# Two nested layernorms computed from one set of statistics, and another order of the work where a Macaron layer passes from its first FFN into attention

## The edit

The outer norm gives (x - m) * (v + e)^-0.5, whose mean is 0 and whose variance is v / (v + e). The inner norm of it is therefore (x - m) * (v(1 + e) + e^2)^-0.5. The kernel after computes statistics once for each sequence and phase, and one power over eight columns gives both factors. In front of an FFN both results are made from `x_res` (`norm_once`, `norm_twice`); in front of attention only the twice normed one. That leaves 12 passes of statistics instead of 24.

The rest is order. The rows of constants are loaded through ScalarE's queue, and x of sequences 1 and 3 comes behind the first expert. ScalarE makes the first twice-normed sequence. `front_add` works in halves. At the entry both transposes, of sequences 0 and 2, lie between the last experts, and k and q are projected before the last dense layer; its output is transposed back, and its residual added, inside step 0, as are all four first V tiles. The attention norms of sequences 1 and 3 take steps 1, 2 and 5, 6; for FFN 2 sequence 0 takes steps 11 to 13, sequence 2 steps 27 to 29, and sequence 1 comes after the last step, in FFN 2.

```diff
+    NORM_STEPS = {}
+    for at, phase, b, stages in ((1, 1, 1, (0, 2)), (5, 1, 3, (0, 2)),
+                                 (NP + 3, 2, 0, (0, 1, 2)), (3 * NP + 3, 2, 2, (0, 1, 2))):
+        for i, stage in enumerate(stages):
+            NORM_STEPS[at + i] = (norm_of(phase, b), b, stage)
...
-            for b in (0, 2, 1, 3):
+            def load_x(b):
                 sp.dma_start(x_res[:, b * TB:(b + 1) * TB, :], x_dram[:, b * TB:(b + 1) * TB, :]).then_inc(x_in[b], 16)
...
-            sp.dma_start(wattn[:], attn_w).then_inc(wdense_in, 16)
-            sp.dma_start(wnext[:], next_w).then_inc(wdense_in, 16)
+            load_x(0)
+            load_x(2)
+            sp.dma_start(wattn[:], attn_w).then_inc(wattn_in, 16)
             def load_expert(f, e):
...
-            for e in range(NW):
+            load_expert(0, 0)
+            load_x(1)
+            load_x(3)
+            for e in range(1, NW):
...
-                rstd(n, n % 2)
+                pool.tensor_tensor(st_rstd[:, n % NSLOT, cols], st_var[:, n % NSLOT, cols], half_pow[:, cols],
+                                   ALU.pow).then_inc(rstd_ready, 1)
+            for n in range(4):
+                rstd(n)
...
                         if e + 1 < TB * k + TB:
                             hidden(e + 1)
+                        if f == 0 and e in (E - 3, E - 2):
+                            act.wait_ge(xin_ready, e - (E - 3) + 1)
+                            high(0 if e == E - 3 else 2)
                         if f == 0 and e == E - 1:
-                            act.wait_ge(xin_ready, 1)
-                            high(0)
+                            qk_high(1, k_hi, 0, C_BK, banks[5])
                         output(e)
...
                 def last_gelu(k):
                     if f == 0 and k == 1:
-                        qk_high(1, k_hi, 0, C_BK, banks[4])
+                        qk_high(2, q_hi, 0, C_BQ, banks[6])
...
                 last_gelu(1)
                 if f == 0:
-                    qk_high(2, q_hi, 0, C_BQ, banks[5])
                     load_table(ACT.Exp)
-                    act.wait_ge(xin_ready, 2)
-                    high(2)
...
+                act.dma_start(const_rows[at:at + src.shape[0], :], src).then_inc(rows_in, 16)
...
+            act.wait_ge(x_in[0], 16)
+            act.wait_ge(shift_ready, 1)
+            for t in range(TB):
+                act.activation(x_norm2[:, t, :], x_res[:, t, :], ACT.Identity, scale=st_rstd[:, 0, TB + t:TB + t + 1],
+                               bias=shift[:, t:t + 1]).then_inc(first_twice, 1)
             act.wait_ge(consts_T, 1)
             act.copy(consts[:], banks[7][:, 0:NCONST]).then_inc(consts_ready, 1)
...
+                if g == 0:
+                    qk_high(g * 2 + 3, k_hi, par, C_BK + nxt, K_BANK)
+                    qk_high(g * 2 + 4, q_hi, par, C_BQ + nxt, Q_BANK)
                 exp_chunk(g, p, 6)
                 exp_chunk(g, p, 7)
-                if g < G - 1:
+                if 0 < g < G - 1:
...
+            def norm_stats(n, b):
+                slot = n % NSLOT
                 for t in range(TB):
-                    dve.bn_stats(stats[:, par, t, :], tile(src, b, t)).then_inc(stats_done, 1)
+                    dve.bn_stats(stats[:, slot, t, :], tile(x_res, b, t)).then_inc(stats_done, 1)
...
-                    dve.bn_aggr(mean_var[:, par, t, :], stats[:, par, t, :]).then_inc(aggr_done, 1)
+                    dve.bn_aggr(mean_var[:, slot, t, :], stats[:, slot, t, :]).then_inc(aggr_done, 1)
                 dve.wait_ge(aggr_done, n * TB + TB)
...
+                if NORMS[n][0] != 1:
+                    dve.tensor_scalar(st_var[:, slot, 0:TB], mean_var[:, slot, :, 1], EPS, None, ALU.add)
+                dve.tensor_scalar(st_var[:, slot, TB:2 * TB], mean_var[:, slot, :, 1], 1.0 + EPS, EPS * EPS,
+                                  ALU.mult, ALU.add).then_inc(var_ready, 1)
...
+            def norm_once(n, b):
+                slot = n % NSLOT
                 dve.wait_ge(rstd_ready, n + 1)
                 for t in range(TB):
...
+                    dve.tensor_scalar(tile(x_norm, b, t), tile(x_res, b, t), mean_var[:, slot, t, 0:1],
+                                      st_rstd[:, slot, t:t + 1], ALU.subtract, ALU.mult).then_inc(normed_once, 1)
+            def norm_twice(n, b):
+                slot = n % NSLOT
+                dve.wait_ge(rstd_ready, n + 1)
+                for t in range(TB):
+                    dve.tensor_scalar(tile(x_norm2, b, t), tile(x_res, b, t), mean_var[:, slot, t, 0:1],
+                                      st_rstd[:, slot, TB + t:TB + t + 1], ALU.subtract, ALU.mult
+                                      ).then_inc(normed_twice, 1)
...
-                for j, b in enumerate(PAIRS_OF_SEQUENCES[k]):
-                    dve.wait_ge(attn_full, 4 * f + 2 * k + j + 1)
-                    dve.wait_ge(x0T_ready, 4 * f + 2 * k + j + 1)
-                    dve.tensor_tensor(x0T[:, b, :], N_BANK[j][:], x0T[:, b, :], ALU.add).then_inc(xattn_ready, 1)
+                for half in range(2):
+                    cols = slice(half * 2 * P, half * 2 * P + 2 * P)
+                    for j, b in enumerate(PAIRS_OF_SEQUENCES[k]):
+                        dve.wait_ge(attn_full, 4 * f + 2 * k + j + 1)
+                        dve.wait_ge(x0T_ready, 4 * f + 2 * k + j + 1)
+                        dve.tensor_tensor(x0T[:, b, cols], N_BANK[j][:, cols], x0T[:, b, cols], ALU.add
+                                          ).then_inc(xattn_ready, 1)
...
-            norm_pair(0, (0, 2))
+            dve.wait_ge(x_in[0], 16)
+            norm_stats(0, 0)
+            dve.wait_ge(x_in[2], 16)
+            norm_stats(1, 2)
+            dve.wait_ge(rstd_ready, 1)
+            dve.scalar_tensor_tensor(shift[:], mean_var[:, 0, :, 0], -1.0, st_rstd[:, 0, TB:2 * TB], ALU.mult, ALU.mult
+                                     ).then_inc(shift_ready, 1)
+            norm_once(0, 0)
+            norm_once(1, 2)
+            norm_twice(1, 2)
             dve.wait_ge(consts_ready, 1)
             front(0, 0)
             front_add(0, 0)
-            norm_pair(4, (1, 3))
+            dve.wait_ge(x_in[1], 16)
+            norm_stats(2, 1)
+            dve.wait_ge(x_in[3], 16)
+            norm_stats(3, 3)
+            norm_once(2, 1)
+            norm_once(3, 3)
+            norm_twice(2, 1)
+            norm_twice(3, 3)
             front(0, 1)
             front_add(0, 1)
             residual(0, 0)
             dve.wait_ge(resid_done, 2)
-            norm_stats(8, 0, 0, x_res)
-            norm_stats(9, 1, 2, x_res)
-            norm_apply(8, 0, 0, x_res, x_norm)
-            dve.wait_ge(normed, TB * 9)
...
-            norm_apply(9, 1, 2, x_res, x_norm)
-            norm_apply(10, 0, 0, x_norm, x_norm2)
-            dve.wait_ge(normed, TB * 10)
-            norm_stats(11, 1, 2, x_norm)
+            norm_stats(4, 0)
+            norm_stats(5, 2)
+            norm_twice(4, 0)
+            norm_twice(5, 2)
             dve.wait_ge(xin_full, 1)
             x_affine(0, banks[3]).then_inc(xin_ready, 1)
             x_low(0, 1)
-            norm_apply(11, 1, 2, x_norm, x_norm2)
-            qk_low(1, k_lo, k_hi, 0, C_BK, banks[4])
-            qk_low(2, q_lo, q_hi, 0, C_BQ, banks[5])
-            residual(0, 1)
             dve.wait_ge(xin_full, 2)
-            x_affine(2, banks[6]).then_inc(xin_ready, 1)
+            x_affine(2, banks[4]).then_inc(xin_ready, 1)
             x_low(2, 2)
-            dve.wait_ge(resid_done, B)
+            qk_low(1, k_lo, k_hi, 0, C_BK, banks[5])
+            qk_low(2, q_lo, q_hi, 0, C_BQ, banks[6])
             dve.wait_ge(bv_in, 16)
             dve.wait_ge(mask_ready, 1)
...
+                if g == 0:
+                    residual(0, 1)
                 reciprocals(g, p % 2, 0)
                 if g >= 2 and has_v(g - 1):
                     evac_v(v_place(g - 1)[1], v_place(g - 1)[0], g)
                 mask_max(b, p, 6)
                 mask_max(b, p, 7)
-                if g < 2:
-                    evac_v(2 * g, 0, g)
-                    evac_first_v(g)
+                if g == 0:
+                    evac_v(0, 0, 0)
+                    evac_first_v(0)
+                    qk_low(g * 2 + 3, k_lo, k_hi, par, C_BK + nxt, K_BANK)
+                    qk_low(g * 2 + 4, q_lo, q_hi, par, C_BQ + nxt, Q_BANK)
+                    evac_v(2, 0, 1)
+                    evac_first_v(1)
+                    dve.wait_ge(resid_done, B)
                 norm = norm_work(g)
                 if norm:
                     n, nb, stage = norm
                     if stage == 0:
                         if b >= 1:
                             dve.wait_ge(out_added, 2 * b)
-                        norm_stats(n, n % 2, nb, x_res)
+                        norm_stats(n, nb)
                     if stage == 1:
...
+                        norm_once(n, nb)
                     if stage == 2:
-                        dve.wait_ge(normed, n * TB)
```

(146 more changed lines are left out.)

40 lines of the change are left out of this document (8 added, 32 removed).

## The program it belongs to

```python
# x: (4, 512, 128) float32
def _layernorm(x, axis=-1, eps=1e-05):          # the outer one
    return (x - mean(x)) / sqrt(var(x) + eps)

def ffn(x, ln_g, ln_b, attn_w, attn_b, w1, b1, w2, b2, next_w, next_b):
    # inner layernorm: the same formula, then * g + b
    x_attn = layernorm(x, ln_g, ln_b) @ attn_w + attn_b + x      # rows x 128
    g = x_attn.reshape(2, 8, 128, 128)                           # 2 micro batches, 8 experts
    h = gelu(einsum('metd,edf->metf', g, w1) + b1)               # 512 wide
    y = einsum('metf,efd->metd', h, w2) + b2
    return gelu(y @ next_w + next_b)

def attn(x, ...):       # 16 heads of 64, causal, 512 positions, 4 sequences
    x = layernorm(x, ln_w, ln_b)
    q, k, v = x @ W_q + b_q, x @ W_k + b_k, x @ W_v + b_v
    return softmax(causal(q @ k.T / 8)) @ v @ W_o + b_o

x = x + 0.5 * ffn(_layernorm(x), ...)
x = x + attn(_layernorm(x), ...)
x = x + 0.5 * ffn(_layernorm(x), ...)
```

## Where the time went without the edit

| | before |
|---|---|
| median of 3 runs | 448.82 us (447.27 to 451.74) |
| profiled execution, its own time | 449.3 us |
| span of its profile | 447.4 us |
| PE busy | 411.2 us, 92% |
| DVE busy | 338.7 us, 76% |
| ACT busy | 297.9 us, 67% |
| POOL busy | 253.3 us, 57% |
| mean granted TensorE clock | 0.988 |
| first expert matmul of FFN 1 starts | 18.45 us |
| first score matmul of step 0 starts | 59.76 us |
| last z of attention evacuated | 398.7 us |

### One profiled run, no edit

How to read it: one execution, slowest core, us unless ns; L and a number is a source line. 1 busy time by engine, 2 the same in 40 slices (tenths; PEclk the granted TensorE clock), 3 DMA queues, 4 the chain that set the end, 5 groups by cost and what they waited for, 6 DMA issues and landing times.

```text
span 447.4 us, 8289 instructions
## 1 busy us (share of the span) xinstructions
PE 411.2 (92%) x2769; PEld 309.7 (69%) x2769; DVE 338.7 (76%) x1119; ACT 297.9 (67%) x814; POOL 253.3 (57%) x375
## 2 busy tenths in 40 slices
PE   2799966899999999999999999999999998999996
PEld 1586844677666688766677787667788765679783
DVE  6797766699999867899987669998856999634211
ACT  1475575487877766678787667778855877743553
POOL 4272516586888765486787447776744868600000
PEclk9999988899999999999999999999999999999999
DMA  6981080000100000010000000000000000001511
GB/s 185 247 242 52 1 236 1 0 1 2 48 1 0 2 1 2 1 49 2 0 2 2 0 1 15 34 2 1 1 1 2 1 1 1 1 1 36 153 47 48
DMA packets 24085, 15.96 MB, mean 36 GB/s; under 512 B 7086, under 2 KB 20844, under 8 KB 24044
## 3 DMA queue, kind: packets, MB, share of 16 engines
q1 hardware_dynamic: 24044, 15.44, 12.5%
HBM read 12.29 MB, written 1.05 MB: 30 GB/s over the span
## 4 chain that ended last, share of the span: by engine, by line
PE 62%; DVE 31%; ACT 4%; issue 1%; DMA 1%; POOL 0%; DVEq 0%
PE bank L920 15%; PE bank L885 11%; DVE x_norm L564 8%; PE bank L929 6%; PE bank L904 6%; PE bank L811 5%; PE bank L773 4%; PE bank L822 4%; DVE probT L688 4%; DVE stats L554 3%; DVE q_lo L617 3%; DVE prob L672 3%; PE bank L775 3%; PE bank L774 3%; DVE k_lo L617 3%; ACT prob L495 3%
## 5 line engine op out<-in xcount | busy, mean ns | idle before, releaser
L383 POOL TENSOR_TENSOR prob<-prob,row_rec 128x256 f32<-128x256 f32 (+3 forms) x256 | 176.7, 724 | 106.0 <-DVE row_rec L679 106.0
L495 ACT ACTIVATE prob<-prob,neg_max 128x256 f32<-128x256 f32 (+3 forms) x256 | 140.7, 551 | 61.4 <-DVE neg_max L672 61.4
L672 DVE CUSTOM_DVE_ANT_0 prob<-bank,mask 128x256 f32<-128x256 f32 (+3 forms) x256 | 110.1, 484 | 9.4 <-PE bank L775 7.6
L904 PE MATMUL bank<-ident,prob 128*128 128x128 f32 x640 | 89.1, 276 | 4.8 <-DVE probT L688 3.3
L904 PEld LDWEIGHTS bank<-ident,prob 128*128 128x128 f32 x640 | 75.6, 141 | 21.4 <-DVE probT L688 7.4
L920 PE MATMUL bank<-probT,v_sb 128*64 128x256 f32 (+3 forms) x512 | 76.0, 439 | 0.0
L505 ACT COPY probT<-bank 128x512 f32<-128x512 f32 (+1 forms) x96 | 48.6, 512 | 25.3 <-PE bank L904 24.0
L688 DVE COPY probT<-bank 128x512 f32<-128x512 f32 (+1 forms) x96 | 55.4, 592 | 13.0 <-PE bank L904 12.9
L920 PEld LDWEIGHTS bank<-probT,v_sb 128*64 128x64 f32 x512 | 33.9, 136 | 42.8 <-issue 37.6
L346 POOL TENSOR_TENSOR st_rstd<-st_var,half_pow 128x4 f32<-128x4 f32 x24 | 24.4, 1018 | 52.1 <-DVE st_var L559 52.1
L495 ACT ACTIVATION_READ_ACCUMULATOR prob<-prob,neg_max 128x1 f32 x256 | 48.1, 188 | 0.0
(11 more groups left out here) (77 smaller groups left out, 669.8 us busy)
## 6 DMA issues: line engine op xcount, KB each, us to landing
w_sb<-in_L_ffn_w SPq DMA_DIRECT2D x32, 256.0 KB, 3.9
x_res<-in_L_attn_resid_stream SPq DMA_DIRECT2D x4, 256.0 KB, 3.5
xcur_hi<-xT_hi SPq DMA_DIRECT2D x4, 256.0 KB, 2.3
xcur_lo<-xT_lo SPq DMA_DIRECT2D x4, 256.0 KB, 2.6
out_x<-x_res SPq DMA_DIRECT2D x4, 256.0 KB, 2.4
probT<-in_L_attn_W_q SPq DMA_DIRECT2D x1, 512.0 KB, 8.0
probT<-in_L_attn_W_k SPq DMA_DIRECT2D x1, 512.0 KB, 9.3
probT<-in_L_attn_W_v SPq DMA_DIRECT2D x1, 512.0 KB, 8.0
```

The costliest lines, as they stand in the source:

```text
L383: pool.tensor_tensor(chunk, chunk, row_rec[:, p % 2, s:s + 1].broadcast_to([P, P * (qi + 1)]), ALU.mult).then_inc(prob_ready, 1)
L495: act.activation(chunk, chunk, ACT.Exp, bias=neg_max[:, p % 2, s:s + 1], scale=-1.0, accum_out=row_sum[:, p % 2, s:s + 1]).then_inc(exp_do ...
L672: dve.tensor_tensor_reduce(prob[:, p % 2, h, Q_AT[qi]:Q_AT[qi] + w], src, mask[:, S - w:S], -SCALE, BIG, ALU.add, ALU.min, neg_max[:, p % ...
L904: ins = pe.transpose(bank[:, at + (qi - key) * P:at + (qi - key + 1) * P], prob[:, p % 2, h, Q_AT[qi] + key * P:Q_AT[qi] + (key + 1) * P], ...
```

## Expected

TensorE was taken to bound most of the span, waiting for VectorE's norms or a serial chain where the change acts. 4 + 1.5 + 0.7 + 4 + 4 = 14.2 us, so 448.8 becomes 434.6 us, between 430 and 441.

## On the chip

Change in run time: -4.2%.

| | before | after |
|---|---|---|
| median | 450.05 us (447.27 to 451.74, 4 runs) | 430.69 us (430.36 to 431.04, 4 runs) |
| ratio | | 0.9576, 95% interval 0.9520 to 0.9631 |
| profiled execution, its own time | 449.3 us | 430.87 us |
| span of its profile | 447.4 us | 429.1 us |

The change takes 19.4 us off the medians and 18.3 us off the two spans. The kernel after is faster by 4.2%. These are the first lines of its page: the span, the busy time of each engine, and the granted clock in 40 slices.

The account below looks back on a forecast made before the run.

Parts of the forecast that it names:

- The head: Before the first expert matmul: one statistics round per sequence gone, one apply on ScalarE, halved add; 4 us, all on the path.
- FFN 1: Second round of transposes in FFN 1: with less in front, the applies are over before it begins; 1.5 us.
- The start of step 0: Entry into attention: step 0 starts 0.7 us sooner, on top of what its shortening gives.
- Steps 0 and 1: Entry: transposes and k, q projections move under the experts, transposes back and residual into step 0; shorter by 4 us.
- Steps 2 to 7: Attention steps of phase one: half of the norm stages go; 2 us.
- Steps 8 to 31: Later attention steps: six of twelve norm stages go; 2 us.
- The tail: After the last steps: no change, since the moved norm lies under TensorE's work.
- The other side: Step 0 crowds VectorE, TensorE idles at lower clock, transfer queue still full: costing 15 us gives 450 us; slower: 0.02.

## Review

### Why the prediction was right, and which of its steps were not

**The main cause.** Two parts, nearly equal, make the 19.4 us. With the fold alone, that is one set of statistics for each sequence and the order at the head and at the entry into attention left as it was, the kernel went from 449.1 to 439.2 us, about 10 us. With the old order at the entry put back, the kernel after took 438.6 us instead of 430.7, so the new entry order is worth 7.9 us; 6.0 of them lie in steps 0 and 1, which take 26.1 us with the old order and 20.0 with the new one, since TensorE waits less there and keeps its clock better. The new order in the head is worth nothing measurable (438.6 against 439.2 us). These sum to 18.4 us; the missing 0.9 us is the spread of the kernel before, whose median was 450.05 us beside the kernel after and 449.1 us beside the others. The 10 us are not all due to the statistics. They hold the move of the norm of sequence 1 out of the attention steps to behind the last step. By an estimate this is worth 2.3 us: the eight steps that carried it became 2.6 us shorter, and the eight that still carry the norm of sequence 0 only 0.4 us. No run took that move by itself.

**The size.** 434.6 us was forecast, in a range of 430 to 441, and 430.7 was measured, near the lower end. The sum of 14.2 us for 18.3 us between the traces was short because one term was too large by 2.2 us and three were too small by 1.2, 3.0 and 2.0 us; the others were within 0.2 us. So the total lies inside the range, 0.7 us above its foot, and the direction was right, but the surplus in the head hid part of what the other terms lacked, and that is luck.

**The head: forecast 4 us, 1.8 us in the trace.** This step failed. The forecast took the time that VectorE and ScalarE would save there and put all of it on the path to the first expert matmul. In the kernel before, though, TensorE had its constants by 8.3 us and from then on waited only 2.0 us for the norms; the rest of the head up to 18.45 us was its own work and the evacuations in between. With the fold alone that wait is 0.2 us and the first expert matmul starts at 16.63 us, all of the 1.8 us that there is. The new order of the head bought nothing on top. In the kernel after TensorE waits 1.0 us for the copy of the constants, which stands behind ScalarE's four activations, at 10.09 us instead of 8.07. In front of it GpSimd's power over eight columns takes 1.6 us, where four took 1.0; ScalarE's first use of its table, 1.28 us, moved from 0.8 us, where it cost nothing, to 7.24 us; and the constants land at 9.0 instead of 7.7 us. The Trainium skill, in "ScalarE: Activation LUTs", section "What ACT_TABLE_LOAD costs", puts the load alone at about 1283 ns; the 1.28 us of this trace agree. But the table is not the link that ends the head: with it loaded at 4.28 us the transposes came 0.8 us sooner and the first expert matmul at 16.60 us instead of 16.64, since the matmuls in between took 3.11 us instead of 2.32. TensorE begins the head slowly: 16 transposes took 3.67 us, and the same 16 take 1.91 us at 30.6 us. When it becomes faster was not the same in these runs (14.7 us in the kernel after, 15.5 us with the table early).

**FFN 1: forecast 1.5 us, 1.4 us measured.** Right, and by the mechanism that was named. With fewer passes in front of them the applies end at 29.5 us, before the transposes at 30.6 us; in the kernel before they ended at 34.8 us, and TensorE waited 1.1 us for them. An apply that runs beside one of GpSimd's weight subtractions is as slow as ever, 2.5 us instead of 0.34, as long as the subtraction (2.4 us); but two of the eight meet one now, and three did before. The Trainium skill, in "SBUF — State Buffer", section "Terms", says of the shared port pair that VectorE and GpSimd take that pair for a whole instruction and the loser is blocked; the long applies agree with that, though no run here took the subtraction away.

**The start of step 0: forecast 0.7 us, 1.9 us measured.** Too small by 1.2 us. Between the fifth expert and step 0 TensorE was busy 19.2 of 20.0 us in the kernel before, and 18.1 of 18.1 us in the kernel after. So 0.8 us of the gain were waits, about what was forecast, and 1.1 us was work that left the stretch: the transposes back moved into step 0. The transposes of sequence 2 and the k and q projections still lie in it, between and behind the last experts. With the fold alone this stretch gained 0.3 us, so the rest is order.

**Steps 0 and 1: forecast 4 us, 7.0 us measured.** The largest miss. What the new order saves in waits and work was sized well: at full clock on both sides, with idle stretches filled by dummy matmuls, the two steps go from 23.1 to 18.75 us, 4.4 us. What the forecast left out was the clock. It named a lower clock only as a danger of the new order, while the old order was the one that had it: 0.81 over these 27.0 us, with TensorE idle for half of step 0 and a fifth of step 1. The filled waits alone made the kernel before 3.1 us faster (446.0 us, ratio 0.9936, 0.9914 to 0.9959) and its two steps 3.9 us shorter. The new order has shorter waits, its clock is 0.91, and in the profiled execution it loses 1.3 us to the clock instead of 3.9: 2.6 us more gained. With its one wait of 3.0 us filled by dummies as well, the kernel took 429.6 us instead of 430.7. Of the parts of that order, four V tiles in step 0 instead of two give 1.6 us (432.3 us with two in each step), because step 0 ends with q_lo on VectorE and takes the tiles in its idle time. The other 6.3 us of the new entry order were not separated into its parts.

**Steps 2 to 7: forecast 2 us, 2.1 us measured.** Right; with the fold alone the same stretch takes the same 71.3 us.

**Steps 8 to 31: forecast 2 us, 4.0 us measured.** The mechanism was right, the stage was priced too low. The steps that carried the norm of sequence 1 took 9.28, 9.85, 9.28 and 9.85 us in the kernel before (by the evacuations of z from 265.88 to 304.14 us) and 8.89, 8.90, 8.90 and 8.88 us in the kernel after, which has nothing there. A stage of statistics costs 0.4 us of a step and a stage of applies 0.95 us, so that sequence alone gives 2.7 us. The steps with the norms of sequences 0 and 2, which have one stage less, give 0.4 and 0.9 us. These are the four steps by windows, before and after (stretch, length, busy us of PE, PEld, DVE, ACT, POOL):

```profile
265.88:304.14 38.26, 36.49 (x266) 26.29 (x265) 37.14 (x123) 30.16 (x90) 28.53 (x43) 1.00 0.04 15
...
251.30:286.87 35.57, 35.57 (x265) 26.29 (x264) 29.75 (x96) 30.25 (x90) 26.48 (x41) 1.00 0.04 16
```

VectorE was busy for 37.1 of the 38.3 us. The forecast put its 2 us beside TensorE's idle time (1.6 us in 40). The four steps gave 2.7 us where TensorE idles 1.8 us, so 0.9 us came out of time that the window counts as busy, though the matmuls there are the same ones.

**The tail: forecast no change, 0.2 us measured.** Right: from z of step 31 to the fifth expert of FFN 2 it took 27.1 us in the kernel before and 27.0 us in the kernel after, with the norm of sequence 1 added on VectorE in between.

**The other side.** The strongest way to it, four V evacuations, a residual and two splits on VectorE in step 0, did not come about: VectorE was busy for 7.4 of 8.8 us there, but what the next scores wait for, q_lo, was put ahead of the last two V evacuations, and TensorE waited 0.4 us for it. A lower clock did come, in step 1, and cost 1.3 us.

### What to carry to other kernels

Where TensorE waits in pieces of 2 to 4 us, look at the granted clock of that stretch before a change to its order is priced: closing the waits can pay twice, once for the wait and once for the matmuls behind it, and a few dummy matmuls in the waits measure the second part by itself. A stage of VectorE inside a step that TensorE seems to bound is priced by the length of steps with and without it, not by TensorE's idle time. Work that is taken off the first chain of a kernel brings only what the next link allows: count what the engine behind it waited for that work. Here it was 2.0 us, and 1.8 us was gained; the arrival of the constants and a slow first stretch of TensorE lay right behind the norms.

### What the hardware showed that was not expected

- Seven unused matmuls of 128x512 made the kernel before 3.1 us faster. In its stretches the clock followed the waits: 1.00 from 58 to 62 us, 0.81 and 0.76 in the next two stretches of 4 us, 1.00 from 70 to 74 us, and 0.59 and 0.55 from 74 to 82 us. TensorE had waited 2.6 us before 65.0 us and 3.6 us before 73.25 us.
- The fall is not the same in every run. The kernel before ran from 447.3 us at a mean clock of 0.994 to 451.7 us at 0.984, without any change to it. Behind the same wait of 3.0 us for k_lo the clock of step 1 was 0.85 in the profile of the kernel after, and 1.00 in the one with the early table. With two V tiles in each of steps 0 and 1 it stayed at 1.00 through waits of 2.1, 1.8 and 2.1 us. What decides it stays open here. Nor does the mean clock alone set the time: one run of the kernel after had 1.00 and took 430.52 us, no less than its others.
- The granted clock reads 1.00 in the head, where 16 transposes took 3.67 us against 1.91 us later. In that stretch the durations tell the rate and the column doesn't.
- An apply on VectorE (`tensor_scalar`, 128x128) took 0.34 us, and 2.5 us each time it ran beside a subtraction of 2.4 us on GpSimd.
- GpSimd's power took 1.01 to 1.04 us for 128x4 and 1.6 us for 128x8 (two in 3.26 us), so it is not a fixed cost at this size.
